# First attention: all products of a group ahead of its transposes, the values' product a group later, the output product in the fourth group

**Profile.** How to read it: one execution, slowest core, us unless ns; L and a number is a source line. 1 busy time by engine, 2 the same in 40 slices (tenths; PEclk the granted TensorE clock), 3 DMA queues, 4 the chain that set the end, 5 groups by cost and what they waited for, 6 DMA issues and landing times. The chain is left out here.

```text
span 902.1 us, 18781 instructions
## 1 busy us (share of the span) xinstructions
PE 817.9 (91%) x6315; PEld 705.8 (78%) x6315; DVE 625.3 (69%) x1616; ACT 460.1 (51%) x1012; POOL 427.5 (47%) x460
## 2 busy tenths in 40 slices
PE   6899999999999999999998768996889999818996
PEld 5778888888888898888886556775678888718885
DVE  4667776776777777767767624787487888407996
ACT  4465565556565655565565413440255655305663
POOL 0355555555555555555546510132215666524765
PEclk9999999999999999999999878996699999967999
DMA  6402102111110121021001005110334564435652
GB/s 214 129 1 71 41 20 70 49 30 51 58 57 12 58 69 47 12 69 58 23 13 36 24 34 217 38 33 13 104 143 123 134 193 64 47 65 160 192 169 93
DMA packets 54293, 68.47 MB, mean 76 GB/s; under 512 B 10209, under 2 KB 48482, under 8 KB 53090
## 3 DMA queue, kind: packets, MB, share of 16 engines
q1 hardware_dynamic: 48098, 59.42, 20.4%
q0 software_dynamic: 6144, 8.39, 5.5%
HBM read 51.00 MB, written 16.79 MB: 75 GB/s over the span
## 5 line engine op out<-in xcount | busy, mean ns | idle before, releaser
L597 POOL TENSOR_TENSOR a_prob<-a_prob,a_negmax 128x480 f32<-128x480 f32 x128 | 123.6, 986 | 212.5 <-DVE a_negmax L739 212.5
L542 ACT ACTIVATE a_prob<-a_prob,a_rstd_b 128x240 f32<-128x240 f32 x256 | 112.9, 490 | 79.2 <-POOL a_prob L597 77.6
L605 POOL TENSOR_TENSOR a_prob<-a_prob,a_rden 128x480 f32<-128x480 f32 x128 | 126.7, 1011 | 2.2 <-DVE a_rden L749 2.2
L630 DVE TENSOR_TENSOR a_otl<-ap_pv,a_oth 128x512 fp32r<-128x512 f32 x64 | 44.2, 691 | 102.5 <-ACT a_oth L533 102.4
L730 DVE TENSOR_TENSOR a_prob<-ap_sim,a_bias 128x480 f32<-128x480 f32 x128 | 77.6, 648 | 6.5 <-PE ap_sim L413 6.5
L413 PEld LDWEIGHTS ap_sim<-a_kt,a_qt 64*128 64x128 f32 x1024 | 62.1, 187 | 24.1 <-issue 23.1
L328 PE MATMUL ap_job<-a_xth,a_wqhi 128*128 128x256 f32 x256 | 77.7, 303 | 2.6 <-ACT a_v L503 1.8
L426 PE MATMUL ap_t<-ident,a_prob 128*120 128x128 f32 x512 | 70.9, 281 | 8.9 <-POOL a_prob L605 8.9
L739 DVE TENSOR_REDUCE a_negmax<-a_prob 128x4 f32<-128x480 f32 x128 | 76.9, 642 | 0.0
L328 PE MATMUL ap_job<-a_wohi,a_oth 128*128 128x256 f32 x256 | 73.0, 285 | 3.4 <-DVE a_otl L630 3.3
L525 ACT COPY a_pt<-ap_t 120x512 f32<-120x512 f32 x128 | 69.7, 597 | 8.5 <-PE ap_t L426 8.4
(11 more groups left out here) (266 smaller groups left out, 2237.4 us busy)
## 6 DMA issues: line engine op xcount, KB each, us to landing
expert_raw<-in_we SPq DMA_DIRECT2D x8, 1536.0 KB, 7.2
a_xt<-in_xt SPq DMA_DIRECT2D x16, 256.0 KB, 3.1
a_xin<-in_x SPq DMA_DIRECT2D x16, 256.0 KB, 4.0
a_xres<-in_x SPq DMA_DIRECT2D x16, 256.0 KB, 2.8
x<-a_x SPq DMA_DIRECT2D x16, 256.0 KB, 4.0
xn<-a_xn SPq DMA_DIRECT2D x16, 256.0 KB, 2.2
l_x<-x SPq DMA_DIRECT2D x16, 256.0 KB, 3.0
l_xr<-x SPq DMA_DIRECT2D x16, 256.0 KB, 2.7
```

The lines of the kernel that those rows point to most:

```text
L542: last = nc.scalar.activation(ap, ap, ACT.Exp, scale=rstd_x[b.par][:, t:t + 1])
L597: nc.gpsimd.tensor_tensor(ap, ap, negmax[g % 2][:, odd, :].unsqueeze(2).to_broadcast([P, TT * 2, J]), ALU.add).then_inc(shifted, 1)
L605: nc.gpsimd.tensor_tensor(ap, ap, rden[g % 2][:, odd, :].unsqueeze(2).to_broadcast([P, TT * 2, J]), ALU.mult).then_inc(normed, 1)
```

**Timings so far.**

| what | before |
|---|---|
| median of 3 runs | 901.95 us (901.17 to 902.08) |
| profiled execution: time, span | 904.69 us, 902.1 us |
| TensorE busy over the span | 817.9 us (91%) |
| VectorE / ScalarE / GpSimd busy | 625.3 / 460.1 / 427.5 us |
| mean granted TensorE clock | 0.945 |

**Reference program.**

```python
# x (16, 256, 256), context (16, 120, 256), 16 heads of 64
q = layernorm(x) @ Wq.T
k, v = split(context @ Wkv.T)
sim = einsum('bhid,bhjd->bhij', q, k) * 64 ** -0.5
attn = softmax(where(mask, sim, -big), axis=-1)
out = einsum('bhij,bhjd->bhid', attn, v)
x1 = x + out @ Wout.T + b_out
xn1 = layernorm(x1)
scores = xn1 @ Wg.T          # for the experts that follow
```

**Modification.** On TensorE a group is now: scores, all jobs, transposes (two groups late), values (three groups late). ScalarE copies the transposed probabilities after the exponentials and jobs. The output product `y`, both `v` jobs and the gate are in the fourth group (g = 3); `x1t` is in the third; the normalisation of `x1` moves from the end of group 3 to the next block's group 0. At the start the leading parts of the `v` weights are made one group earlier.

```diff
-        JOBS = ([[("k", 0, 2), ("k", 0, 3), ("q", 1, 0)],
-                 [("q", 1, 1), ("q", 1, 2), ("x1t", -2, 0)],
-                 [("y", -1, 0), ("v", 1, 0)],
-                 [("q", 1, 3), ("v", 1, 1), ("gate", -2, 0)]],
+                 [("q", 1, 1), ("q", 1, 2)],
+                 [("q", 1, 3), ("x1t", -2, 0)],
+                 [("gate", -2, 0), ("y", -1, 0), ("v", 1, 0), ("v", 1, 1)]],
                 [[("q", 1, 0), ("q", 1, 1)],
-                 [("q", 1, 2), ("q", 1, 3), ("x1t", -2, 0)],
-                 [("y", -1, 0), ("k", 1, 0)],
-                 [("k", 1, 1), ("v", 1, 0), ("v", 1, 1), ("gate", -2, 0)]])
+                 [("q", 1, 2), ("q", 1, 3)],
+                 [("k", 1, 0), ("k", 1, 1), ("x1t", -2, 0)],
+                 [("gate", -2, 0), ("y", -1, 0), ("v", 1, 0), ("v", 1, 1)]])
...
         def groups(beta, g):
             late = (beta.shift(-1), g + 2) if g < 2 else (beta, g - 2)
-            return (beta, g), late
+            last = (beta.shift(-1), g + 1) if g < 3 else (beta, 0)
+            return (beta, g), late, last
...
 # TensorE
                     if b.real():
                         sim(b, g1)
-                    ahead = jobs_ahead(beta, g)
-                    for n in jobs(beta, g)[:ahead]:
+                    for n in jobs(beta, g):
                         job(beta, g, n)
                     if b2.real():
                         transposes(b2, g2)
-                    for n in jobs(beta, g)[ahead:]:
-                        job(beta, g, n)
-                    if b2.real():
-                        values(b2, g2)
+                    if b3.real():
+                        values(b3, g3)
...
 # ScalarE
-                    ahead = jobs_ahead(beta, g)
-                    if ahead:
-                        job(beta, g, 0)
-                    if b2.real():
-                        pt_copy(b2, g2)
+                    job(beta, g, 0)
                     if b.real():
                         exps(b, g1, 0)
                     job(beta, g, 1)
...
                     for n in jobs(beta, g)[2:]:
                         job(beta, g, n)
                     if b2.real():
-                        out_leading(b2, g2)
+                        pt_copy(b2, g2)
+                    if b3.real():
+                        out_leading(b3, g3)
                     if not beta.at_least(0):
-                        for name in (("k1",), ("k2", "k3"), ("v0", "v1"), ())[g]:
+                        for name in (("k1",), ("k2", "k3", "v0", "v1"), (), ())[g]:
...
 # GpSimd
-                    if g == 2 and beta.shift(-1).real():
-                        rsqrt(1, beta.shift(-1))
+                    if g == 0 and beta.shift(-2).real():
+                        rsqrt(1, beta.shift(-2))
...
 # VectorE
-                    if b2.real():
-                        out_rest(b2, g2)
+                    if b3.real():
+                        out_rest(b3, g3)
...
-                    c, d = beta.shift(1), beta.shift(-1)
+                    c, d = beta.shift(1), beta.shift(-2)
...
-                    if g == 3 and d.real():
+                    if g == 0 and d.real():
...
                         normal_x1(d)
```

More of the change, by code:

```diff
@@ L201, in jobs @@
             return range(len(JOBS[beta.par][g]))
-        def jobs_ahead(beta, g):
-            return int(JOBS[beta.par][g][0][0] != "y")
         def job_bank(beta, g, n):
@@ L447, in block_of @@
                 for g in range(GROUPS):
-                    (b, g1), (b2, g2) = groups(beta, g)
+                    (b, g1), (b2, g2), (b3, g3) = groups(beta, g)
                     if b.real():
                         sim(b, g1)
-                    ahead = jobs_ahead(beta, g)
-                    for n in jobs(beta, g)[:ahead]:
+                    for n in jobs(beta, g):
                         job(beta, g, n)
@@ L611, in block_of @@
                 for g in range(GROUPS):
-                    (b, g1), _ = groups(beta, g)
+                    (b, g1), _, _ = groups(beta, g)
                     if b.real():
@@ L758, in block_of @@
                 for g in range(GROUPS):
-                    (b, g1), (b2, g2) = groups(beta, g)
+                    (b, g1), _, (b3, g3) = groups(beta, g)
                     if b.real():
```

**Outcome.** Run time went up by 12.3%.

The change made the kernel slower: 1012.26 us (1011.32 to 1014.87) against 901.56 us (900.76 to 902.08), a ratio of 1.123, 95% interval 1.121 to 1.126. That is 110.7 us, more than the predicted 68 and outside the range of 930 to 990.

The account below looks back on a forecast made before the run. It took the loop of ScalarE, VectorE and GpSimd, without TensorE, to bound the first attention: 8.0, 9.1, 7.1 and 11.7 us, 35.9 against 31.0 a batch, 74 us over 15 batches; partly absorbed, 970 us, range 930 to 990.

Parts of the forecast that it names:

- the length of the ring: First attention, groups 0, 1 and 2, from one add_bias to the next: about 8.0, 9.1 and 7.1 us.
- the third group of every other batch: Group 2 of the first attention: 7.1 us, one figure used for every batch.
- count of ScalarE's copies: Loop with the a_pt copies behind the exponentials, 1.0 us more: about 7.1 us with two jobs, 7.6 with three.
- the fourth group's 11.7 us: Group 3: output product's start to values' product an estimated 9.3 us; with values, a_oth and a_otl 11.7.
- the sum over batches: First attention: 35.9 us a batch against 31.0, so 4.9 more, over 15 batches 74 us.
- taking back part of it: Part of the 74 us may be absorbed where engines run ahead, so 970 us was taken.
- fewer switches between kinds of product: TensorE, first attention: a few tenths of a microsecond saved a batch; other side 0.3 us, about 897 us; faster 0.08.

**Why the prediction was right in its mechanism and too low in its size.**

**The main cause.** A group is a quarter of a batch, four of its 16 heads. ScalarE, VectorE and GpSimd form a ring that closes once a group: mask and maxima, shift, exponentials, leading part `a_oth`, rest `a_otl`, and then the next group's mask. The change put ScalarE's two `a_pt` copies into that ring and made three of the four groups shorter on TensorE, by moving the output product and both `v` products into the fourth. Work that had been hidden under long groups then set the time. With the copies alone moved out of the ring the kernel took 977.5 us instead of 1012.3. With the statistics and other small work moved ahead of `a_otl` as well it took 954.1. With the ring opened, so that a group's mask no longer waits for `a_otl` of the group before, it took 932.4. In all three kernels TensorE's program was the changed one, so 80 of the 110 us went away without a change to it. Not all of that was brought in on the other engines: `a_otl` and the statistics stood ahead of the next mask in the kernel before too. The copies' new place alone is worth 34.8 us. The other 75 us are left when the copies are put back. That the short groups, meeting a ring nearly as long as before, bring them is argued: at 954.1 us the ring held no `a_pt` copies and less small work than in the kernel before, and the kernel was still 51 us slower than that one.

The ring exists because each engine takes its program in order. The Trainium skill says so in "PSUM — Partial Sum Buffer", section "Engine vs sequencer instructions": the queues of ScalarE, VectorE and GpSimdE are strict FIFO. The trace agrees: `a_oth` at 292.81 stood behind `a_pt`, though its input had been done for a microsecond.

**Right: the length of the ring.** The prediction said about 8.0, 9.1 and 7.1 us for the first three groups, from one mask to the next. The trace shows 7.7 us for the first where it has two jobs and 8.2 where it has three (two `k` and a `q`, a line of the job table that stays as it was), 9.1 and 9.4 for the second, and 7.1 for the third where it holds one `q` job and the transposes of `x1`.

**Wrong: the third group of every other batch.** The prediction took 7.1 us for the third group in all batches. In every second one two `k` products come first, and they need the context's rest `a_ctxl`, which VectorE makes behind `a_otl`. The prediction counted that split as VectorE time in the second group, and overlooked that TensorE now stands before it. TensorE waited 4.9 us, then ran at the lower clock for 4 us, and the group took 8.5 us instead of 7.1. By the prediction's own count of ScalarE's copies (7.1 us with two jobs, 7.6 with three) it should have put 7.6 there. Over the kernel this wait is 35.9 us in 7 waits, the largest of TensorE's in this stage. It is a part of the ring's cost and not one to be added to it: it fell to 24.6 us when the copies were put back, and to 13.5 us when the rests were moved ahead of `a_otl` as well.

**Wrong: the fourth group's 11.7 us.** The prediction added up this group, which holds the output product `y` and both `v` products, from products at full clock. In every second batch TensorE waited 1.7 us for VectorE's mask and 1.9 us for the transposed `x1` just before, and the granted clock then was 0.50. A third wait of 1.1 us, for `a_otl`, fell into this slow stretch. The first 17 or so of the 48 products of `y` started 0.21 us apart instead of 0.11, about 1.7 us lost in the batch read. This group took 13.3 to 14.7 us in such a batch and about 12.2 in the others. With the third group's it makes 2.0 us a batch more than predicted (7.8 and 13.0 us on average, against 7.1 and 11.7), by estimate 28 us over 14 batches.

Once the fourth group began with a `v` product, which covers the waits, in the kernel with the ring opened, it took 912.8 us instead of 932.4 and the granted clock was back at 1.00. That run removed waits and slow stretches together; how the 19.7 us divide between them wasn't measured.

The Trainium skill, in "TensorE: Matmul & The Clock Gate", section "HAM oscillation — how this bites in real kernels", tells of a kernel whose waits recur in each step, so that the next step starts at the lower clock each time. The trace agrees that it recurs: the first fourteen output products started at a granted clock of 1.00 and of 0.50 by turns, and the mean from 90 to 480 us was 0.91, where the kernel before had 1.00. The waits of the page's kernel are about 3 to 5 us, those of the trace 1.7 and 1.9 us.

**Wrong: the sum over batches.** The prediction took 4.9 us more a batch (35.9 against 31.0), times 15. That left out the start and the end, which it put at nothing. To the next-to-last output product the batches take 37.8 us instead of 30.8 (14 intervals: 90.0 to 619.4 us, and 75.5 to 506.7 before), 98 us. The first output product comes 14.5 us later, and the last interval is 5.3 us shorter (18.6 against 23.9). That makes 107 us. With the predicted 35.9 the same sum would be near 80 us.

**Wrong: taking back part of it.** The sum gave 74 us, and the prediction named 970 because engines that run ahead might absorb some. In the kernel before the ring absorbed nothing: with two copies of about 1 us in all put between exponentials and `a_oth` in it, and nothing else, it took 969.1 us instead of 902.2. I had expected 912 to 932 there, from the small waits of TensorE. They were no sign of slack: the ring was about as long as the groups.

**What stays open.** 11.5 us remain after all edits, 6.7 of them in a later first output product and 5.3 in the intervals after it by the trace. Whether they belong to the new TensorE order wasn't isolated, and a ring opened further than in the kernel before may hide a part of that order's cost. No run had the new TensorE order with all other engines as before; the nearest, with the copies alone put back, was 75 us slower than the kernel before. The prediction's few tenths of a microsecond saved by fewer switches between kinds of product were not seen in any run.

**What to carry to other kernels.**

Before moving work between places of one engine, write down the ring: which instruction waits for which on every engine until the same instruction of the next step, and its length beside that of the shortest step. Idle time ahead of an instruction isn't slack if the instruction ends the ring; here VectorE idled 2.9 us in a group, and with 1.2 us of statistics moved into that idle time the group still fell from 9.1 to 7.7 us. Measure the ring before the change too: where it is already as long as the steps, a step made shorter on one engine still waits for it. If a step must be long, put the work that covers a wait at its head, since TensorE can pay for a wait a second time at the lower clock. Here 1.5 us of waits were followed by slow products that lost about 3 us more.

**What the runs showed of the hardware that I had not expected.**

The granted clock fell behind short waits. In the kernel with the ring opened it was 1.00 up to 240.9 us. There a wait of 0.54 us, 1.03 us of small gate products and a wait of 0.95 us followed on one another, and then came 6.4 us at 1.2 GHz. The clock fell within the second wait. The next output product of the same kernel, behind waits of 0.34 and 0.18 us, ran at 2.4 GHz. What brings the clock down was not tested by itself.

VectorE's `a_ctxl` took 0.65 us in one place and 1.49 us in another. The rows of both engines stand side by side in the kernel with the `a_pt` copies out of the ring and all small work ahead of `a_otl`:

```profile
271.80 1.49 DVE L622 TENSOR_TENSOR a_ctxl<-a_ctxt,a_ctxh 128x480 fp32r<-128x480 f32 x1
```

```profile
270.84 1.93 POOL L597 TENSOR_TENSOR a_prob<-a_prob,a_rden 128x480 f32<-128x480 f32 x2
```

The first is VectorE's timeline, the second GpSimd's. The slow one began while GpSimd normalised (270.84 to 272.77); the fast one, in the kernel after (302.92 us), fell into a pause of GpSimd (300.4 to 305.9). That GpSimd held it up is argued from the times alone and wasn't tested.
